# Global attention in units of 256 queries with all four heads of a group, with new orders of the work on each engine

**Profile.** One profiled execution on the slowest core, in us unless ns is written; L12 is line 12 of the kernel. 1 busy time (PEld: TensorE's weight loads), 2 busy tenths in 40 slices (PEclk: granted clock), 3 DMA queues, 4 the chain that ended last, 5 costly groups with the idle time before them and its releaser, 6 DMA issues.

```text
span 260.3 us, 6528 instructions
## 1 busy us (share of the span) xinstructions
PE 216.1 (83%) x2455; PEld 117.8 (45%) x2455; DVE 163.5 (63%) x523; ACT 194.1 (75%) x282; POOL 90.4 (35%) x196
## 2 busy tenths in 40 slices
PE   5965875999877977798897989999987789759890
PEld 3953242443233323344554334324455565647780
DVE  1786397156209813789959882511378989988845
ACT  4226888399999999898879999998787564575441
POOL 8810376302151115865900186100265130701200
PEclk9998599599999999999999999999999999999997
DMA  6507016100000170100161010000001100020011
GB/s 167 155 15 191 0 42 147 37 3 0 0 3 0 35 169 0 29 16 3 42 142 25 0 39 3 1 3 0 3 13 30 43 4 4 25 57 3 0 45 40
DMA packets 12352, 9.95 MB, mean 38 GB/s; under 512 B 3648, under 2 KB 9280, under 8 KB 12320
## 3 DMA queue, kind: packets, MB, share of 16 engines
q1 hardware_dynamic: 11728, 9.18, 14.6%
q10 hardware_dynamic: 592, 0.34, 0.5%
HBM read 2.09 MB, written 1.05 MB: 12 GB/s over the span
## 4 chain that ended last, share of the span: by engine, by line
PE 55%; ACT 15%; DVE 13%; issue 10%; POOL 3%; DMA 2%; SPq 1%; ACTq 1%; DVEq 0%
PE ps L1059 19%; ACT probs L663 13%; PE ps L1027 8%; PE ps L1155 5%; PE ps L1147 5%; PE ps L1066 4%; PE ps L1138 3%; PE ps L1123 3%; PE ps L1019 3%; PE ps L1055 2%; POOL probs L534 2%; DMA q_stack<-turned_q 1%; DMA w_raw_g<-in_L_attn_g_wq 1%; DVE acc_t L751 1%; PE ps L1011 1%
## 5 line engine op out<-in xcount | busy, mean ns | idle before, releaser
L663 ACT ACTIVATE probs<-ps 128x1024 f32<-128x1024 f32 x160 | 153.0, 1030 | 26.1 <-PE ps L1027 16.2
L534 POOL TENSOR_SCALAR_AFFINE_SELECT probs<-probs 128x256 f32<-128x256 f32 (+1 forms) x112 | 50.5, 469 | 81.3 <-ACT probs L663 80.3
L1059 PE MATMUL ps<-probs,v_even 128*32 128x512 f32 (+3 forms) x384 | 41.0, 515 | 9.5 <-POOL probs L534 5.4
L1027 PE MATMUL ps<-q_stack,k_stack_g 32*128 32x512 f32 (+3 forms) x384 | 37.9, 427 | 7.6 <-ACT probs L663 5.6
L1059 PE MATMUL ps<-probs,v_odd 128*32 128x512 f32 (+3 forms) x384 | 40.7, 512 | 2.1 <-POOL probs L534 1.6
L1027 PEld LDWEIGHTS ps<-q_stack,k_stack_g 32*128 32x128 f32 x384 | 17.3, 192 | 48.5 <-ACT probs L663 41.5
L808 DVE COPY v_raw<-ps 128x64 f32<-128x64 f32 x16 | 3.5, 221 | 27.7 <-PE ps L1123 27.7
L1059 PEld LDWEIGHTS ps<-probs,v_even 128*32 128x32 f32 x384 | 9.3, 111 | 21.7 <-ACT probs L663 13.7
L1059 PEld LDWEIGHTS ps<-probs,v_odd 128*32 128x32 f32 x384 | 10.2, 111 | 15.8 <-issue 9.9
L1155 PEld LDWEIGHTS ps<-w2q,h_t 128*128 128x128 f32 x128 | 15.3, 191 | 3.8 <-issue 2.9
L1155 PE MATMUL ps<-w2q,h_t 128*128 128x128 f32 x128 | 16.7, 280 | 0.2 <-ACT h_t L619 0.2
(11 more groups left out here) (129 smaller groups left out, 341.9 us busy)
## 6 DMA issues: line engine op xcount, KB each, us to landing
q_stack<-turned_q SPq DMA_DIRECT2D x30, 128.0 KB, 2.4
x<-in_L_attn_hidden SPq DMA_DIRECT2D x4, 256.0 KB, 4.1
k_stack_g<-turned_k SPq DMA_DIRECT2D x8, 128.0 KB, 2.4
v_shift<-v_turn SPq DMA_DIRECT2D x3, 192.0 KB, 2.4
out<-x SPq DMA_DIRECT2D x2, 256.0 KB, 2.5
out<-x SPq DMA_DIRECT2D x4, 128.0 KB, 1.8
w1n<-in_L_ffn_W SPq DMA_DIRECT2D x1, 256.0 KB, 2.8
w2n<-in_L_ffn_W SPq DMA_DIRECT2D x1, 256.0 KB, 3.0
```

The lines of the kernel that those rows point to most:

```text
L534: ins = nc.gpsimd.affine_select(out=blk, in_=blk, compare_op=ALU.is_ge, fill=0.0, base=0, pattern=[[0, len(run)], [1, P]], channel_multipl ...
L663: nc.scalar.activation(probs[step % RING][:, :, :], ps[:, bank:bank + 2, :], ACT.Exp, scale=SCALE)\
L1027: ins = nc.tensor.matmul(ps[:, banks[g], at:at + width], k[rows[g], kt * P:(kt + 1) * P], q[rows[g], 2 * unit.part + h, q0:q0 + width], st ...
L1059: ins = nc.tensor.matmul(ps[rows, unit.bank, q0:q0 + width], (v_even, v_odd)[h][b][:, kt, g, :], p[:, g % 2, at:at + width], start=first a ...
```

**Starting point.**

| | before |
|---|---|
| median of 3 runs (lowest to highest) | 263.12 us (262.2 to 263.13) |
| the profiled execution: time | 262.02 us |
| the profiled execution: span | 260.3 us |
| TensorE matmuls (PE) busy | 216.1 us, 83% |
| ScalarE (ACT) busy | 194.1 us, 75% |
| VectorE (DVE) busy | 163.5 us, 63% |
| GpSimd (POOL) busy | 90.4 us, 35% |
| the chain that ended last: PE, ACT, DVE, issue, POOL, DMA | 55%, 15%, 13%, 10%, 3%, 2% |

**Computes.**

```python
x = hidden
x = x + global_latent_attn(rmsnorm(x, norm1_w), g_wq, g_kv_down, g_k_up, g_v_up, g_wo)   # 16 heads of 8, 4 key/value heads, causal
x = x + local_gqa_attn(rmsnorm(x, norm2_w), l_wq, l_wk, l_wv, l_wo)                      # the same shape, window of 32
...
x = layernorm(L0_attn_hidden + x)
h = relu(x @ quantize(W1).T + b1)                                                        # 128 -> 512, weights -1, 0, 1
x = layernorm(x + h @ quantize(W2).T + b2)                                               # 512 -> 128
```

**Patch.** Each global unit now holds 256 queries (half a or b of a chunk) with all four query heads. A fill multiplies the keys of one tile with 256 queries of two heads, a pair; a unit goes through its key tiles for the first pair and then for the second, and its last fill is the last diagonal tile of all four heads. The number of fills stays 72 global and 8 local ones; 48 of the exponentials' results are masked, where 80 were, each by one instruction. The constants of local attention and of the second sequence's values are made on GpSimd behind the masks of chunk 0, and not first. The orders of all engines and FILL_UNITS are new.

```diff
@@ ORDER["pe"], from the end of global attention's chunk 2 on
-        X.L1 a s a s K.G3 s a Q0.G3 s Q1.G3 a s P0.L1 a s P1.L1 a s s a s W.L2 a s a W.F0 s a a s a a s a K.L1 s a s Q0.L1 s a
-        a s X.F0 a s X.L2 a s P0.L2 a s H0.F0 s a a s a H1.F0 s a H2.F0 s a H3.F0 s a Y0.F0 s a Y1.F0 s a Y2.F0 s Y3.F0 a s a
-        s P1.L2 a s a s a s a K.L2 a Q0.L2 W.L3a W.F1 s W.L3b X.L3a s a X.F1 P0.L3a X.L3b a H0.F1 P0.L3b H1.F1 H2.F1 H3.F1
-        W.F2a Y0.F1 Y1.F1 K.L3a Y2.F1 Q0.L3a Y3.F1 s K.L3b Q0.L3b W.F2b a X.F2a s W.F3a a H0.F2a X.F2b H1.F2a H2.F2a H0.F2b
-        H3.F2a W.F3b H1.F2b Y0.F2a H2.F2b Y1.F2a X.F3a H3.F2b X.F3b Y0.F2b Y1.F2b H0.F3a H0.F3b H1.F3a H1.F3b H2.F3a H2.F3b
-        H3.F3a H3.F3b Y0.F3a Y0.F3b Y1.F3a Y1.F3b
+        X.L1 s P0.L1 s a s K.G3 a s a Q0.G3 a s W.F0 a s a Q1.G3 s P1.L1 a s a s X.F0 a s a H0.F0 s a K.L1 s a W.L2 s X.L2 a s
+        a P0.L2 s a s Q0.L1 a s a s P1.L2 a s H1.F0 a s a H2.F0 s K.L2 a s a s W.L3a a s Q0.L2 a s a s W.F1 a s H3.F0 a X.L3a
+        s a P0.L3a s a s Y0.F0 a Y1.F0 s a Y2.F0 s Y3.F0 a s a K.L3a s Q0.L3a a s X.F1 a s a H0.F1 s a s W.L3b a X.L3b W.F2a
+        H1.F1 P0.L3b a W.F2b H2.F1 H3.F1 Y0.F1 Y1.F1 Y2.F1 Y3.F1 K.L3b Q0.L3b s a X.F2a X.F2b W.F3a H0.F2a H0.F2b H1.F2a W.F3b
+        H1.F2b H2.F2a H2.F2b H3.F2a H3.F2b X.F3a Y0.F2a Y0.F2b Y1.F2a X.F3b Y1.F2b H0.F3b H0.F3a H1.F3b H1.F3a H2.F3b H2.F3a
+        H3.F3b H3.F3a Y0.F3b Y0.F3a Y1.F3b Y1.F3a
@@ ORDER["pool"], its beginning
-        LC VS.G0 m m m m m m m m VS.G1 m m m m m m m m m m m m XA.L0 m m m m m m m m m m VS.G2 m m m m m m m m m VS.L0 m m m m
+        VS.G0 m m m m m m VS.G1 m m m m m m LC m XA.L0 VS.G2 m m m m VS.L0 m m m m m m m m m m XA.L1 m m VS.G3 m m m m m m
...
 FILL_UNITS = """
-    c0p0 c0p0 c0p0 c0p0 c0p0 c0p1 c0p1 c0p1 c0p1 c0p1 c1p0 c1p0 c1p0 c1p0 c1p0 c1p0 c1p0 c1p0 c1p0 c1p0 c1p0 c1p0 c1p0
-    c1p1 c1p1 c1p1 c1p1 c1p1 c1p1 c1p1 c1p1 c1p1 c1p1 c1p1 c1p1 c1p1 c2p0 c2p0 c2p0 c2p0 c2p0 c2p1 c2p1 c2p1 c2p1 c2p1
-    l0t0 l0t1 c3p0 c3p0 c3p0 c3p0 c3p0 c3p0 c3p0 c3p0 c3p0 c3p0 c3p0 c3p0 c3p0 c3p1 c3p1 c3p1 c3p1 c3p1 c3p1 c3p1 c3p1
-    c3p1 c3p1 c3p1 c3p1 c3p1 l1t0 l1t1 l2t0 l2t1 l3t0 l3t1
+    c0a c0a c0a c0b c0b c0b c0b c0b c0b c0b c1a c1a c1a c1a c1a c1a c1a c1a c1a c1a c1a c1b c1b c1b c1b c1b c1b c1b c1b
+    c1b c1b c1b c1b c1b c1b c1b l0t0 l0t1 c2a c2a c2a c2b c2b c2b c2b c2b c2b c2b c3a c3a c3a c3a c3a c3a c3a c3a c3a c3a
+    c3a l1t0 l1t1 c3b c3b c3b c3b c3b c3b c3b c3b c3b c3b c3b c3b c3b c3b c3b l2t0 l2t1 l3t0 l3t1
     """
-LAST_WIDE = 75
+LAST_WIDE = 77
...
-def global_fills(qc):
-
-    first = qc * CT
-    fills = [[(h, kt, 0, CHUNK, 0)] for kt in range(first + 1) for h in range(2)]
-    fills += [[(h, first + 1, P, CHUNK - P, 0), (h, first + 3, 3 * P, P, CHUNK - P)] for h in range(2)]
-    fills += [[(h, first + 2, 2 * P, 2 * P, h * 2 * P) for h in range(2)]]
+def global_fills(qc, half):
+
+    first = qc * CT + 2 * half
+    q = 2 * half * P
+    fills = [[(pair, h, kt, q, 2 * P, h * 2 * P) for h in range(2)] for pair in range(2) for kt in range(first + 1)]
+    fills += [[(pair, h, first + 1, q + P, P, (2 * pair + h) * P) for pair in range(2) for h in range(2)]]
     return fills
...
                 if kind == "LC":
+                    global_values(1)
                     local_constants()
...
-                    runs = [[0, 2, 4, 6]] if cols == [0, 2 * P] else [[at // P, CT + at // P] for at in cols]
-                    for run in runs:
-                        blk = blocks[:, run[0]::run[1] - run[0], :][:, 0:len(run), :]
-                        ins = nc.gpsimd.affine_select(out=blk, in_=blk, compare_op=ALU.is_ge, fill=0.0, base=0,
-                                                      pattern=[[0, len(run)], [1, P]], channel_multiplier=-1)
-                    ins.then_inc(masked, 1)
+                    blk = blocks[:, ::CT // len(cols), :]
+                    nc.gpsimd.affine_select(out=blk, in_=blk, compare_op=ALU.is_ge, fill=0.0, base=0,
+                                            pattern=[[0, 2 * len(cols)], [1, P]], channel_multiplier=-1).then_inc(masked, 1)
...
                         to = heads_out[0]
-                        nc.vector.tensor_tensor(to[:, :, 2 * unit.part:2 * unit.part + 2, :], both[:, :, :, 0:HD],
-                                                inv.unsqueeze(3).broadcast_to([P, 16, 2, HD]), ALU.mult).then_inc(heads_done, 1)
+                        to = to[:, 8 * unit.part:8 * unit.part + 8, :, :]
+                        for pair in range(2):
+                            n = slice(8 * pair, 8 * pair + 8)
+                            ins = nc.vector.tensor_tensor(to[:, :, 2 * pair:2 * pair + 2, :], both[:, n, :, 0:HD],
+                                                          inv[:, n, :].unsqueeze(3).broadcast_to([P, 8, 2, HD]), ALU.mult)
+                        ins.then_inc(heads_done, 1)
...
                     done = [u.index for u in UNITS_DONE if u.chunk == c and u.local == of_local
-                            and (not of_local or c * CT + 2 * u.part in range(first_tile(chain), first_tile(chain) + n_tiles(chain)))]
+                            and c * CT + 2 * u.part in range(first_tile(chain), first_tile(chain) + n_tiles(chain))]
...
-                    for i, (h, kt, q0, width, at) in enumerate(pieces):
+                    pair, _, kt, _, _, _ = pieces[0]
+                    if kt == 0:
+                        pe.wait_ge(q_stacked[chain][pair], 16 * 4)
+                    for i, (pair, h, kt, q0, width, at) in enumerate(pieces):
                         for g in groups:
                             ins = nc.tensor.matmul(ps[:, banks[g], at:at + width], k[rows[g], kt * P:(kt + 1) * P],
-                                                   q[rows[g], 2 * unit.part + h, q0:q0 + width], start=True, stop=True)
+                                                   q[rows[g], 2 * pair + h, q0:q0 + width], start=True, stop=True)
...
-                            h, kt, q0, width, at = pieces[n]
-                            ins = nc.tensor.matmul(ps[rows, unit.bank, q0:q0 + width], (v_even, v_odd)[h][b][:, kt, g, :],
+
+                            pair, h, kt, q0, width, at = pieces[n]
+                            to = (2 * pair - 2 * unit.part) * P + q0
+                            ins = nc.tensor.matmul(ps[rows, unit.bank, to:to + width], (v_even, v_odd)[h][b][:, kt, g, :],
                                                    p[:, g % 2, at:at + width], start=first and n == 0,
                                                    stop=last and n == len(pieces) - 1)
```

More of the change, by code:

```diff
@@ L37 @@
     "pe": """
-        I.4 WD X.G0 WU P0.G0 P1.G0 X.G1 D.23 K.G0 Q0.G0 Q1.G0 P0.G1 P1.G1 D.4 s s a s a s a s K.G1 a s Q0.G1 s a Q1.G1 a s GM
-        a s a s T1 a s T2 a s X.G2 a s a W.L0 s a s P0.G2 a s a s P1.G2 a s a s X.L0 a s a s a s a s P0.L0 a s P1.L0 a s s a a
-        s a K.G2 s a s Q0.G2 a s Q1.G2 a s a s a s a s a s a s X.G3 a s K.L0 s P0.G3 a s P1.G3 a s a Q0.L0 s a a s W.L1 a s
-        X.L1 a s a s K.G3 s a Q0.G3 s Q1.G3 a s P0.L1 a s P1.L1 a s s a s W.L2 a s a W.F0 s a a s a a s a K.L1 s a s Q0.L1 s a
@@ L46 @@
-        H3.F3a H3.F3b Y0.F3a Y0.F3b Y1.F3a Y1.F3b
+        I.8 WD X.G0 WU I.2 P0.G0 P1.G0 X.G1 D.23 K.G0 Q0.G0 Q1.G0 P0.G1 P1.G1 D.4 s s a s a s K.G1 s a Q0.G1 s a s a a s a
+        Q1.G1 s a s X.G2 a s P0.G2 a s P1.G2 a s a GM s a s a s W.L0 a X.L0 s a P0.L0 s a P1.L0 s a s a s T1 a s T2 a s K.G2 a
+        s a Q0.G2 s a K.L0 s a Q0.L0 s a s a s Q1.G2 a s a s a s a s a s a s a s X.G3 a s P0.G3 a s P1.G3 a s s a W.L1 s a a
+        X.L1 s P0.L1 s a s K.G3 a s a Q0.G3 a s W.F0 a s a Q1.G3 s P1.L1 a s a s X.F0 a s a H0.F0 s a K.L1 s a W.L2 s X.L2 a s
@@ L47 @@
+        H3.F3b H3.F3a Y0.F3b Y0.F3a Y1.F3b Y1.F3a
         """,
     "act": """
[L49 to L56, removed]
+        XE.G0 M.G0 XE.G1 SQ0.G0 SQ1.G0 GN.G0 KE.G0 Q0E.G0 QA.G0 WS SQ0.G1 e e SQ1.G1 e e GN.G1 e e e e e e e e e e e e e e e e
@@ new lines @@
+        XE.G2 e e e e SQ0.G2 e e e e e e e e SQ1.G2 XE.L0 e e GN.G2 e e e e e e e e SQ0.L0 e e SQ1.L0 e e KE.G2 GN.L0 e e e e
+        e e e e e e e e e e e e e e e e e e e e e e XE.G3 e e SQ0.G3 e e e e e e SQ1.G3 e e GN.G3 XE.L1 e e e e e KE.G3 e e
+        Q0E.G3 e e e SQ0.L1 e e e e G1.F0 e e SQ1.L1 e e XE.F0 GN.L1 e e e e e e e e XE.L2 e e e e e e e e e e SQ0.L2 SQ1.L2 e
+        e GN.L2 e e H2E.F0 e e KE.L2 e e e e e e e e e e e e G1.F1 XE.L3a e e e e SQ0.L3a e e GN.L3a e e e e e e e e e e G2.F0
@@ L57 @@
+        XE.F1 e e H0E.F1 e e e e XE.L3b H1E.F1 SQ0.L3b H2E.F1 H3E.F1 GN.L3b G1.F2b KE.L3b QX.L3b QY.L3b G2.F1 G1.F2a e e
+        XE.F2a XE.F2b H0E.F2a H0E.F2b H1E.F2a G1.F3a H2E.F2a H2E.F2b H3E.F2a H3E.F2b XE.F3a G1.F3b XE.F3b G2.F2a H0E.F3b
+        H0E.F3a G2.F2b H1E.F3b H1E.F3a H2E.F3b H2E.F3a H3E.F3b H3E.F3a G2.F3b G2.F3a
         """,
     "dve": """
-        WDE WQ.0 WUE R0.G0 R1.G0 N1.G0 N2.G0 N3.G0 N4.G0 M.G1 Q1E.G0 R0.G1 R1.G1 WQ.1 HR N1.G1 N2.G1 N3.G1 KE.G1 N4.G1 M.G2 u
```

(48 more changed lines are left out.)

**Predicted.** ScalarE and TensorE were taken as both near full during global attention, neither afterwards. The sum was 263.1 - 18 (shorter local stretch) + 6 (moved work) + 1 (narrower matmuls) = 252 us, range 245 to 259.

**After the run.** Faster: a run takes 1.3% less time than it did.

| | before | after |
|---|---|---|
| median of 20 runs (lowest to highest) | 263.18 us (260.51 to 268.49) | 261.31 us (257.36 to 263.8) |
| the profiled execution: span | 260.3 us | 258.4 us |
| PE busy | 216.1 us, 83% | 221.2 us, 86% |
| ACT busy | 194.1 us, 75% | 192.1 us, 74% |
| DVE busy | 163.5 us, 63% | 172.1 us, 67% |

The ratio of after to before is 0.9866, 95% interval 0.9832 to 0.9899: 1.3% or 3.5 us faster. It compares undisturbed runs alone, of after 8 of the 20, so it is not the ratio of the medians, by which after is 1.9 us faster. The forecast was 252 us, 11 us faster. (In the diff above, the new order of GpSimd is short of one `m`: the kernel has `LC m m XA.L0`.)

The account below looks back on a forecast made before the run.

Parts of the forecast that it names:

- 38 us of local work shrink to 20: Between the last global value products and the last local unit's scores: preparing chunk 3's first half earlier saves 18 us.
- the 29 us of feed-forward behind them stay: Behind the scores of the last local unit: the 29 us of feed-forward keep their length.
- The moved work costs ScalarE, 89% busy, plus 6 us where it lands: Under the second half's exponentials in chunk 3: L1's four exponentials and the evacuations add 6 us to ScalarE, 89% busy.
- Fewer masks in chunk 0 give about 1 us: In chunk 0's global attention: fewer, larger masks give back about 1 us.
- the second pair of queries takes again: In chunk 0: the second pair of queries, needed one fill sooner, about takes the masks' 1 us again.
- Two 256-column matmuls overlap, plus 1 us: In global scores and values: two 256-column matmuls replacing one of 512 are expected to overlap, costing 1 us.
- the rival that they do not: In global scores and values: narrower matmuls do not overlap, 24 us, half where TensorE limits: 264 us; slower given 0.08.

**Why the prediction was right in direction and three times too large.**

The change makes global attention in units of 256 queries with all heads, so that the first half of the last chunk is ready while the second half is still computed. It was forecast to save 11 us and saved 3.5 (ratio 0.9866). **The main cause: the tail behind global attention became 12.4 us shorter, but the work taken out of it was paid for almost in full in the stage where it went, chunk 3's global attention, which became 11.4 us longer because TensorE was already 95% busy there.**

- *After the last global product, 38 us of local work shrink to 20, and the 29 us of feed-forward behind them stay: minus 18.* The mechanism was right, the size was not. The last global products of before ended at 195.9 us and not at 193.5, which is the end of those of the last fill but one. So the local stretch, up to the scores of the last local unit, was 35.5 us and fell to 20.6: minus 14.9. That it came out near 20 is in part luck, since the 18 us taken off the true 35.5 would have given 17.5. With the first half's preparation put back behind global attention and the units kept, the kernel was 8.9 us slower than after, with a tail of 63.0 us against 52.0. The 29 us behind did not stay: they became 31.4. TensorE stood idle for 2.1 us before the last local unit, its granted clock fell from 1.00 to 0.50 (2.4 to 1.2 GHz) for 10 us, and that unit's scores took 1.96 us instead of 1.08. With 14 filler matmuls in the two waits, before that unit's scores and before its value products, the clock stayed at 1.00 for as long as there were matmuls, these 31.4 us were 28.4, and the tail was 48.6 us.
- *The moved work costs ScalarE, 89% busy, plus 6 us where it lands.* This is the step that failed. The term measured plus 11.4. The row it rested on had TensorE at 19.36 of 20 us beside ScalarE's 17.80, and the forecast itself put the moved TensorE work at 12 to 13 us, then priced only ScalarE's share. In the stage of chunk 3 TensorE was busy for 52.08 of 54.60 us before and 62.98 of 66.00 after: 10.9 us more work, 11.4 us more time. A second set of score matmuls in this stage added 6.0 us of TensorE and made it 4.4 us longer; small copies behind its exponentials added 4.1 us of ScalarE and made it 0.8 us longer. So TensorE was the nearer limit, though not to the last microsecond. At these two prices, 0.7 and 0.2 us for each us added, the 10.9 us of TensorE and the 9.0 of ScalarE that landed there come to an estimated 9 to 10 of the 11.4 us. At the price at which taking work out again gave time back (1.5 us for 3.1 of TensorE and 1.9 of ScalarE) they would be 5. What is left, between 1 and 6 us, has no cause shown.
- *Fewer masks in chunk 0 give about 1 us, which the second pair of queries takes again.* Neither term is shown by itself. After was 3.5 us ahead at the end of chunk 0 (its last unit was read at 50.0 us against 53.5), but 2.3 of these go with a half clock from 45 to 51 us in the profiled execution of before: the old kernel with each 512-column matmul split in two, the same in all else, had full clock there and read that unit at 51.2 us. At the start of chunk 3's stage after was 0.9 us ahead; the old order reached it at 139.2 and 141.3 us in its two profiled executions, the new one at 139.6 to 141.8 in its six, so no gain is left. The exponentials done were 3.9 us ahead of before's at 60 us and level with them at 80; in these 20 us VectorE was busy for 17.7 of 20 us against 6.2 before, with local preparation that the new order has there. That this is what lost it is argued from the traces, and was not tried.
- *Two 256-column matmuls overlap, plus 1 us*, against the rival that they do not and cost up to 12 us net. The step held: with the old kernel's 512-column matmuls split in two and nothing else changed, the time was 0.9979 of before's (0.9933 to 1.0025). Eight narrow matmuls took 0.51 us, like four wide ones.
- The constants of local attention, moved behind chunk 0's masks, were not in the sum; put back in front they left the time at 0.9859 of before's, as with them late.

So by the profiles the -18 became -12.4, the +6 became +11.4, and all ahead of chunk 3's stage gave -0.9 where the forecast, with its 1 us for narrower matmuls, had +1: -1.9 us, of 260.3. These are two single executions; over the runs it was -3.5. Of the 9 us between -11 and -1.9 the mis-sized landing is 5.4, the misread end of global attention 2.4, and the clock in the tail, by the fillers, 2.4 to 3.4; the other way goes what came ahead of the stage, 1.9.

The Trainium skill, page "TensorE: Matmul & The Clock Gate", Part 1, says that the array's clock is gated to 1.2 GHz when TensorE is idle and opened by sustained activity. The trace agrees: 0.50 granted from 226 to 236 us, behind the thin stretch, and 1.00 up to the last matmul with the gaps filled. It also says that how many matmuls run at the low clock varies from run to run of one kernel. That too is seen: the twenty executions of after had a mean granted clock between 0.938 and 0.970 and took 263.8 to 257.36 us, the ones with the higher clock being mostly the shorter.

**What to carry to other kernels.**

Moving work from a thin tail into a dense stage gains little more than the waits between engines: before such a move is priced, take the busy share of every engine in the receiving stage, and charge the moved work to the fullest one (here 95%), not to the engine that the stage is known for. A move like this still pays when the moved chain is mostly latency: here 3.1 us of TensorE in the dense stage bought 11 us of tail. Look then at the clock in the stretch that has become thin, since fillers on idle TensorE gave back another 2.7 us. And read the point at which a stage ends from its last instruction: here the products of the last fill but one were taken for the last, which made the tail 2.4 us too long in the forecast.

**What the runs showed of the hardware.**

- A group of matmuls alone looks longer than it costs: one set of scores spans 0.51 us, and a second set right behind it added 0.23 us on average. The busy time of separate groups is no measure of what one more costs.
- Instructions of VectorE and GpSimd took longer where both engines worked in SBUF at once. In after, from 69.8 us on, three masks took 1.05 us each, with 0.64 for one just before, while VectorE's two steps on `parts_q` took 1.06 and 1.19 us, with 0.66 and 0.43 just before; over the kernel their means rose from 325 to 578 ns and from 483 to 616 against before. These are lines of after's timeline:

```profile
68.91 0.64 POOL L534 TENSOR_SCALAR_AFFINE_SELECT probs<-probs 128x512 f32<-128x512 f32 x1 [2.27 <-ACT probs L662]
69.03 0.66 DVE L889 TENSOR_SCALAR parts_q<-rot 128x256 f32<-128x256 f32 x1
...
69.73 0.43 DVE L890 TENSOR_TENSOR parts_q<-rot,parts_q 128x256 f32<-128x256 f32 x1
69.82 3.15 POOL L534 TENSOR_SCALAR_AFFINE_SELECT probs<-probs 128x512 f32<-128x512 f32 x3 [0.27 <-ACT probs L662]
...
70.96 1.06 DVE L889 TENSOR_SCALAR parts_q<-rot 128x256 f32<-128x256 f32 x1
...
72.05 1.19 DVE L890 TENSOR_TENSOR parts_q<-rot,parts_q 128x256 f32<-128x256 f32 x1
```

  The Trainium skill, page "SBUF — State Buffer", section "SBUF: two separate sides", says that the two engines share a port pair, which a GpSimd instruction or one of certain VectorE instructions, among them those with two inputs in SBUF, holds to its end while the other waits. The longer instructions on both sides agree with it; no run here keeps the two apart to show it.
- A half clock came in different places in different executions of nearly the same program: in the profiled execution of before also from 45 to 51 us (0.50), and in that of the kernel with the split matmuls, which had the same order, not there (1.00).
